# Feed-forward norm out of PSUM, head norms by reductions, the cast of x split over two engines, and the first copy of v done by ACT

**Profile.** How to read it: one execution, slowest core, us unless ns; L and a number is a source line. 1 busy time by engine, 2 the same in 40 slices (tenths; PEclk the granted TensorE clock), 3 DMA queues, 4 the chain that set the end, 5 groups by cost and what they waited for, 6 DMA issues and landing times. The chain is left out here.

```text
span 938.3 us, 28555 instructions; the slowest of 8 cores (931.1 to 938.3 us)
## 1 busy us (share of the span) xinstructions
PE 817.7 (87%) x9821; PEld 666.9 (71%) x9821; DVE 821.2 (88%) x2974; ACT 780.5 (83%) x2463; POOL 680.7 (73%) x823
## 2 busy tenths in 40 slices
PE   2689999999999999998678846899989998999885
PEld 1478888888888888886546634677777776777674
DVE  5899999999999999995259848999999999999961
ACT  3499999999999999999347834899999999989972
POOL 3789899898998998896210008889888888885750
PEclk9799999999999999999777987999999999999986
DMA  8432332333342343212000027213424243241110
GB/s 210 108 89 52 78 97 75 92 76 85 96 97 66 87 100 78 73 36 52 1 18 1 1 46 182 62 52 97 117 59 106 75 112 80 58 95 53 36 32 7
DMA packets 52682, 68.84 MB, mean 73 GB/s; under 512 B 16829, under 2 KB 37178, under 8 KB 52538
## 3 DMA queue, kind: packets, MB, share of 16 engines
q1 hardware_dynamic: 52538, 67.01, 28.1%
HBM read 35.34 MB, written 0.20 MB: 38 GB/s over the span
## 5 line engine op out<-in xcount | busy, mean ns | idle before, releaser
L639 ACT ACTIVATE f_pr<-f_pr,f_mn 128x96 f32<-128x96 f32 x672 | 242.9, 367 | 4.3 <-DVE f_mn L746 4.3
L548 POOL TENSOR_TENSOR f_qk<-f_qk,f_swap 128x512 f32<-128x512 f32 x168 | 215.3, 1282 | 14.1 <-DVE f_swap L712 14.0
L746 DVE CUSTOM_DVE_ANT_0 f_pr<-f_psS,mask,f_norms 128x96 f32<-128x96 f32 x672 | 176.2, 309 | 2.9 <-PE f_psS L837 2.1
L558 POOL TENSOR_TENSOR f_pr<-f_pr,f_rden 128x384 f32<-128x384 f32 x168 | 138.0, 827 | 29.4 <-DVE f_rden L752 28.4
L817 PE MATMUL f_psQ<-w_high,f_xs_high 128*128 128x512 f32 x252 | 121.0, 480 | 22.8 <-DVE f_swap L712 11.8
L639 ACT ACTIVATION_READ_ACCUMULATOR f_pr<-f_pr,f_mn 128x1 f32 x672 | 129.2, 192 | 0.0
L554 POOL TENSOR_TENSOR f_qk<-f_qk,f_norms 128x512 f32<-128x512 f32 x84 | 87.6, 1042 | 51.0 <-DVE f_norms L738 51.0
L708 DVE TENSOR_TENSOR f_qk<-f_psQ,f_tabs 128x512 f32<-128x512 f32 x168 | 114.7, 683 | 6.8 <-ACT f_sq L618 3.7
L845 PE MATMUL f_psTP<-eye,f_pr 128*96 128x128 f32 x672 | 103.3, 277 | 17.2 <-ACT f_prT L646 13.0
L712 DVE TENSOR_TENSOR f_swap<-f_psQ,f_tabs 128x512 f32<-128x512 f32 x168 | 114.0, 679 | 0.6 <-POOL f_qk L548 0.6
L722 DVE TENSOR_REDUCE f_ss<-f_sq 128x8 f32<-128x512 f32 x168 | 111.6, 666 | 0.0
(11 more groups left out here) (131 smaller groups left out, 1816.7 us busy)
## 6 DMA issues: line engine op xcount, KB each, us to landing
f_v_half<-f_v SPq DMA_DIRECT2D x42, 384.0 KB, 5.1
f_v_half<-f_v SPq DMA_DIRECT2D x42, 256.0 KB, 3.7
f_wstage<-in_L_ffn_Wqkv SPq DMA_DIRECT2D x24, 384.0 KB, 5.3
f_wstage<-in_L_ffn_Wqkv SPq DMA_DIRECT2D x15, 512.0 KB, 6.2
f_wo<-in_L_ffn_Wo SPq DMA_DIRECT2D x12, 512.0 KB, 6.4
f_w<-in_L_ffn_W SPq DMA_DIRECT2D x12, 341.0 KB
f_v_half<-f_v SPq DMA_DIRECT2D x30, 128.0 KB, 2.7
f_qk<-in_L_ffn_Wqkv SPq DMA_DIRECT2D x6, 256.0 KB, 9.1
```

Source lines behind the costliest of these rows:

```text
L548: nc.gpsimd.tensor_tensor(chunk, chunk, swap[:, k % 2, :], ALU.add).then_inc(rot_ready, 1)
L558: nc.gpsimd.tensor_tensor(group, group, rden[:, 4 * k:4 * k + 4].unsqueeze(2).broadcast_to([P, 4, KEYS]), ALU.mult).then_inc(p_ready, 1)
L639: last = nc.scalar.activation(pr[:, hd, :], pr[:, hd, :], ACT.Exp, scale=-1.0, bias=mn[:, hd:hd + 1], accum_out=row_sum[:, hd:hd + 1])
L746: last = nc.vector.tensor_tensor_reduce(pr[:, hd, :], S[e][:, k % SU * KEYS:(k % SU + 1) * KEYS], const["mask"][:, int(t == 0), :], norms[ ...
```

**Timings so far.**

| | us |
|---|---|
| time, median of 3 runs (range) | 940.41 (940.28 to 942.74) |
| the profiled execution: its own time | 940.08 |
| the profiled execution: span of its slowest core | 938.3 |
| PE, DVE, ACT, POOL busy in the span | 817.7, 821.2, 780.5, 680.7 |
| first phase, transposes that open tile-layers: one at 110.7, the 17th after it at 404.8 | 17.3 apart |
| second phase, the same: one at 632.6, the 13th after it at 878.7 | 18.9 apart |
| POOL, the feed-forward norm on all 128 channels (L585), 42 of them | 33.9, 807 ns each |
| POOL, the power for the root (L583), 42 | 23.8, 567 ns each |
| DVE, the squares' scaling ahead of the head norms (L727), 60 | 26.0, 433 ns each |
| DVE, copy of the shifted half out of psF (L765), 42 | 9.1, 215 ns each |

**Task.**

```python
x = x + 0.5 * ffn(layernorm(x))      # 6 layers, this change
x = x + attn(layernorm(x))           # one ALiBi attention, untouched
x = x + 0.5 * ffn(layernorm(x))      # the same 6 layers and weights again
# ffn, one of its 6 layers; x is [512, 128], 16 heads of 64, windows of 32
t = shift_tokens(x)                  # the upper 64 channels come from the token before
q, k, v = split(t @ Wqkv)            # 3 x 1024 columns
q, k = l2norm(q) * qs, l2norm(k) * ks     # over the 64 channels of each head
q, k = rotary(q), rotary(k)
x = softmax(8 * q @ k2.T, masked) @ v2 @ Wo + x      # own window and the one before
t = shift_tokens(x)
xn = (t - mean) / sqrt(var + 1e-5) * g + b
a, gate = split(xn @ W1 + b1)
x = (a * gelu(gate)) @ W2 + b2 + x
```

**Change tried.**

- Head norms: the root's three Newton instructions of DVE become two reductions. ACT writes the root three times beside the sum of squares (`cube`), DVE multiplies the four along the last axis and adds minus three roots, which ACT writes in one more small instruction. The factor -0.5 that is left over is put into the rotary tables and the mask. The clamp of the sum of squares becomes a maximum over two columns, and its scale goes into ACT's square.
- Feed-forward norm: PE brings the unshifted half into psF too (one more product with the identity); DVE takes the statistics from psF, adds epsilon, and writes the normed tile from psF (`xn`). POOL keeps the power and loses the copy, the addition and the norm.
- Cast of x: the upper 64 channels' high part is cast by DVE, the lower's by ACT; PE starts the first two terms ahead of the low part.
- v: the copy of chunk 4 out of PSUM (8 heads) goes from DVE to ACT; chunk 5 stays on DVE.
- ACT's table loads for gelu and back have places of their own in the order.
- PIPELINE has new numbers for both phases, so the order of all engines' work is another.

The diff, with the numbers of the table left out:

```diff
--- before.py
+++ after.py
@@ -18,6 +18,7 @@
 ACT = mybir.ActivationFunctionType
 AX = mybir.AxisListType.X
 EXP_AND_LN = "natural_log_exp_and_others"
+GELU = "gelu_and_others"
 
 P = 128
 NB, NT, C = 4, 512, 128
@@ -40,7 +41,7 @@
 LF = len(FCH)
 QK_SCALE = 8.0
 EPS = 1e-5
-MASKED = 1e24 * QK_SCALE * 2 ** 10
+MASKED = -0.5e24 * QK_SCALE * 2 ** 10
 HUGE = 3e38
 SQ_UP, R_UP = 2.0 ** 20, 2.0 ** 10
 H2, D2 = 16, 8
@@ -63,7 +64,7 @@
     cos, sin = np.cos(freqs).astype(f), np.sin(freqs).astype(f)
     sin[:, :DH // 2] *= f(-1.0)
     inv = (f(1.0) / scale).astype(f)
-    scale, inv = scale * f(-QK_SCALE * R_UP), inv * f(R_UP)
+    scale, inv = scale * f(0.5 * QK_SCALE * R_UP), inv * f(-0.5 * R_UP)
     tabs = np.stack([cos * scale, sin * scale, cos * inv, sin * inv], 1)
     return np.ascontiguousarray(tabs.reshape(TPS, P, 4, DH).transpose(1, 0, 2, 3)).astype(f)
 
@@ -118,138 +119,144 @@
 
 
 PIPELINE = {
...
 }
 
@@ -360,8 +367,8 @@
         sq = sb("sq", [P, 2, CH])
         qk = sb("qk", [P, 2, 4, CH])
         swap = sb("swap", [P, 2, CH])
-        ss, ssm, ln_ss, root, step_a, step_b = [sb(n, [P, 2, HEADS]) for n in (
-            "ss", "ssm", "ln_ss", "root", "step_a", "step_b")]
+        ss, cube, last_two = sb("ss", [P, 2, HEADS, 2]), sb("cube", [P, 2, HEADS, 4]), sb("last_two", [P, 2, HEADS, 2])
+        ln_ss = sb("ln_ss", [P, 2, HEADS])
         norms = sb("norms", [P, T, 2, HEADS])
         minus_half = sb("minus_half", [P, 1])
         qT = sb("qT", [P, 2, PAIRS, P])
@@ -400,7 +407,8 @@
             "half_ready", "zeroed", "set_up", "w_high_ready", "w_split")]
         v_moved = [sem(f"v_moved{n}") for n in range(2)]
         first_high, first_split = sem("first_high"), sem("first_split")
-        in_ps, xs_high_ready, xs_ready = sem("in_ps"), sem("xs_high_ready"), sem("xs_ready")
+        in_ps, xs_high_ready, xs_half_ready, xs_ready = [sem(n) for n in (
+            "in_ps", "xs_high_ready", "xs_half_ready", "xs_ready")]
         ta_ps, ta_free = sem("ta_ps"), sem("ta_free")
         qkv_ps, sq_ready, w_ready, rot_ready = [sem(n) for n in ("qkv_ps", "sq_ready", "w_ready", "rot_ready")]
         v_ready = [sem(f"v_ready{n}") for n in range(2)]
@@ -410,8 +418,8 @@
         tp_ps, tp_free = sem("tp_ps"), sem("tp_free")
         o_ps, rden_ready, o_free = [sem(n) for n in ("o_ps", "rden_ready", "o_free")]
         f_ps, f_free = sem("f_ps"), sem("f_free")
-        hb_ready, hs_ready, fst_ready, fmv_ready, fve_ready, frstd_ready, xn_ready = [sem(n) for n in (
-            "hb_ready", "hs_ready", "fst_ready", "fmv_ready", "fve_ready", "frstd_ready", "xn_ready")]
+        hb_ready, fst_ready, fmv_ready, fve_ready, frstd_ready = [sem(n) for n in (
+            "hb_ready", "fst_ready", "fmv_ready", "fve_ready", "frstd_ready")]
         block = ctx.enter_context(nc.Block())
         ident, down, carry = const["ident"], const["down"], const["carry"]
 
@@ -572,18 +580,12 @@
                     pool.wait_ge(o_free, N_OF * (g + 1))
                     if g >= 2:
                         pool.wait_ge(f_free, N_F * (g - 1))
-                    nc.gpsimd.tensor_copy(hs[:, g % 2, 0:C // 2], h_mid[:, t, 0:C // 2]).then_inc(hs_ready, 1)
                     pool.wait_ge(wf_loaded[l % SLOTS_F], N_WF * (l // SLOTS_F + 1))
                     nc.gpsimd.tensor_tensor(hb[:, g % 2, :], h_mid[:, t, :], b2[:, l % SLOTS_F, :],
                                             ALU.add).then_inc(hb_ready, 1)
                 elif part == "stats":
-                    pool.wait_ge(fmv_ready, g + 1)
-                    nc.gpsimd.tensor_scalar(fve[:], fmv[:, 1:2], EPS, None, ALU.add).then_inc(fve_ready, 1)
                     pool.wait_ge(fve_ready, g + 1)
                     nc.gpsimd.tensor_tensor(frstd[:], fve[:], minus_half[:], ALU.pow).then_inc(frstd_ready, 1)
-                    pool.wait_ge(frstd_ready, g + 1)
-                    nc.gpsimd.tensor_scalar(hs[:, g % 2, :], hs[:, g % 2, :], fmv[:, 0:1], frstd[:, 0:1],
-                                            ALU.subtract, ALU.mult).then_inc(xn_ready, 1)
             if pads:
                 pool.wait_ge(pad_loaded, pads.N_LOAD)
                 pads.spread(nc.gpsimd).then_inc(pads_ready, 1)
@@ -607,21 +609,31 @@
                 l, t = divmod(g, T)
                 if part == "in":
                     act.wait_ge(in_ps, g + 1)
-                    nc.scalar.activation(xs_high[0:64, P * t:P * (t + 1)], QKV[0][0:64, 0:P], ACT.Copy)
-                    nc.scalar.activation(xs_high[64:128, P * t + 1:P * (t + 1) + 1], QKV[0][64:128, 0:P],
+                    nc.scalar.activation(xs_high[0:64, P * t:P * (t + 1)], QKV[0][0:64, 0:P],
                                          ACT.Copy).then_inc(xs_high_ready, 1)
+                elif part == "qkv" and k == 4:
+                    act.wait_ge(qkv_ps, 6 * g + k + 1)
+                    if g >= 2:
+                        act.wait_ge(v_moved[g % 2], moved(g - 2))
+                    nc.scalar.activation(v[:, g % 2, 0:8, :], heads8(QKV[1][:, :]), ACT.Copy).then_inc(v_ready[0], 1)
                 elif part == "qkv":
                     if first and g == 0:
                         split_first(k + 2)
                     act.wait_ge(qkv_ps, 6 * g + k + 1)
                     need(act, ss_ready, 4 * g + k - 1)
-                    nc.scalar.activation(sq[:, k % 2, :], QKV[(k + 1) % 2][:, :], ACT.Square).then_inc(sq_ready, 1)
+                    nc.scalar.activation(sq[:, k % 2, :], QKV[(k + 1) % 2][:, :], ACT.Square,
+                                         scale=R_UP).then_inc(sq_ready, 1)
                 elif part == "norm":
                     n, at = slice(NH * k, NH * k + NH), NORMS * g + k + 1
                     act.wait_ge(ssm_ready, at)
-                    nc.scalar.activation(ln_ss[:, n, :], ssm[:, n, :], ACT.Ln).then_inc(ln_ss_ready, 1)
+                    nc.scalar.activation(ln_ss[:, n, :], cube[:, n, :, 0], ACT.Ln).then_inc(ln_ss_ready, 1)
                     act.wait_ge(ln_ss_ready, at)
-                    nc.scalar.activation(root[:, n, :], ln_ss[:, n, :], ACT.Exp, scale=-0.5).then_inc(root_ready, 1)
+                    need(act, norm_ready, at - 1)
+                    nc.scalar.activation(cube[:, n, :, 1:4], ln_ss[:, n, :].unsqueeze(3).broadcast_to(
+                        [P, NH, HEADS, 3]), ACT.Exp, scale=-0.5).then_inc(root_ready, 1)
+                    act.wait_ge(root_ready, 2 * at - 1)
+                    nc.scalar.activation(last_two[:, n, :, 1], cube[:, n, :, 1], ACT.Copy,
+                                         scale=-3.0).then_inc(root_ready, 1)
                 elif part == "rot":
                     act.wait_ge(ta_ps, N_TA * g + k + 1)
                     src = blocks4(TA[:, :])
@@ -653,18 +665,22 @@
                     s = l % SLOTS_F
                     nc.scalar.activation(xnT[:], FB[:, 0:P], ACT.Identity, bias=ln_b[:, s:s + 1],
                                          scale=ln_g[:, s:s + 1]).then_inc(f_free, 1)
+                elif part == "gelu_table":
+                    act.preload_act_table_set(GELU)
+                elif part == "exp_table":
+                    act.preload_act_table_set(EXP_AND_LN)
                 elif part == "gate":
                     act.wait_ge(f_ps, N_F * g + GATE + 1)
                     for c, (_, n) in enumerate(FCH):
                         last = nc.scalar.activation(gate[0:n, c, :], FB[0:n, P * c:P * (c + 1)], ACT.Gelu,
                                                     bias=b1[0:n, l % SLOTS_F, 1, c:c + 1])
                     last.then_inc(f_free, 1)
-                    act.preload_act_table_set(EXP_AND_LN)
 
         @block.vector
         def _(dve):
             nc.vector.memset(mn[:, 0:1], 0.0).then_inc(zeroed, 1)
 
+            nc.vector.memset(ss[:, :, :, 1], 1e-24 * SQ_UP)
             nc.vector.memset(kT[:, :, :, 0:WIN], 0.0)
             nc.vector.memset(v_half[0:WIN, :, 0], 0.0)
             dve.wait_ge(zeroed, 1)
@@ -686,11 +702,15 @@
             for part, k, g in program_order(T, "DVE"):
                 l, t = divmod(g, T)
                 if part == "in":
+                    dve.wait_ge(in_ps, g + 1)
+                    nc.vector.tensor_copy(xs_high[64:128, P * t + 1:P * (t + 1) + 1],
+                                          QKV[0][64:128, 0:P]).then_inc(xs_half_ready, 1)
+                    dve.wait_ge(xs_half_ready, g + 1)
+                    nc.vector.tensor_tensor(xs_low[64:128, P * t + 1:P * (t + 1) + 1], QKV[0][64:128, 0:P],
+                                            xs_high[64:128, P * t + 1:P * (t + 1) + 1], ALU.subtract)
                     dve.wait_ge(xs_high_ready, g + 1)
-                    for r, col in ((slice(0, 64), P * t), (slice(64, 128), P * t + 1)):
-                        last = nc.vector.tensor_tensor(xs_low[r, col:col + P], QKV[0][r, 0:P], xs_high[r, col:col + P],
-                                                       ALU.subtract)
-                    last.then_inc(xs_ready, 1)
```

(55 more changed lines are left out.)

203 lines of the change are left out of this document (137 added, 66 removed).

**After the run.** The kernel now needs 1.5% less time.

The changed kernel takes 926.36 us (925.31 to 927.09), against 940.35 us for the kernel before: a ratio of 0.9845, 95% interval 0.9826 to 0.9864. It is 14 us faster, where 3.6 us slower was forecast.
| | before | after |
|---|---|---|
| profiled execution, its own time | 940.08 | 926.22 |
| span of its slowest core | 938.3 | 924.4 |
| first phase: the last tile-layer opens at | 404.81 | 398.97 |
| second phase: the first tile-layer opens at | 559.40 | 551.85 |
| second phase: the last tile-layer opens at | 878.74 | 870.42 |
| from there to the end | 59.6 | 54.0 |

A forecast was written before the change was run, and what follows sets the result against it. The prediction took DVE as the bound, moving to ACT with the change; 940.4 us plus 5.5 for the first phase minus 2 for the second gave 944 us, with 933 to 953 us in 8 cases of 10.

The forecast's parts named there:

- The step that failed: First phase: ACT becomes the bound with 17.56 us of work per tile-layer, so spacing rises by 0.15 to 0.3 us.
- one small product: PE's only added work in the forecast, given no time of its own.
- DVE, about 1.2 us less per tile-layer: Net DVE saving: v copy, head norms and half copy removed; norm out of PSUM, epsilon and half a cast added.
- the three reductions: What remains on DVE of the head norms' four steps (0.43, 0.43, 0.18, 0.18 us), put at about 0.5 us.
- the norm out of PSUM with epsilon and half a cast: Work that DVE gains per tile-layer, put at about 0.7 us.
- its own term for the norms: DVE's saving on the head norms' steps per tile-layer, put at 0.7 to 1.1 us.
- The sum for the first phase: First phase: 0.15 to 0.3 us more per tile-layer over 24 tile-layers, 4 to 7 us more.
- The second phase is set by waits as well: Second phase: spacing depends on waits too; 0.1 us less per tile-layer over 18 tile-layers, -2 us.
- The chains through norm and cast get shorter: Second phase: the chain through norm, cast and feed-forward shortens by some 2 us per layer of three tiles.
- Fill and drain about even: Start and end of the kernel: about no change in time.
- The strongest way to the other side: First phase stays, its ACT work hidden in overlap; second, waiting on the layer-to-layer chain, gains 0.4 us per tile-layer: about 933 us.
- Faster by over 0.3%: Whole kernel: outcome given chance 0.30, beside 0.22 for within 0.3% and 0.48 for slower by over 0.3%.

**Why the prediction was wrong.**

The main cause of the gain is the v copy's move from DVE to ACT, in the order of work made for it and with the cast of x split over both engines. With the v copy alone put back on DVE the changed kernel took 939.0 us in place of 926.4, so that nearly the whole gain is gone; its first phase then ran at 17.56 us per tile-layer, against 17.13 with the copy on ACT. With the cast given back to ACT it took 943.8 us and its first phase ran at 17.76 us. In the kernel before, and in its order, the v copy moved alone made it slower, 948.8 us, since DVE then stood 0.92 us per tile-layer behind ACT's cast of x; with the cast split as well it took 941.7 us. DVE was busy for 98.6% of the first phase before the change, with not one wait on another engine listed there; the whole change takes 0.53 us per tile-layer off it, while ACT, which looked nearly as full, finds room. By the clock 5.8 of the 13.9 us are gained in the first phase, and 5.6 in the last tile's drain, where the shorter norms count.

The step that failed: the bound moves to ACT, whose work is 17.02 + 0.54 = 17.56 us per tile-layer, so the spacing must rise by 0.15 to 0.3 us. That ACT would become full was right: after the change it is busy for 99.1% of the first phase. The sum was wrong, since it took ACT's busy time for ACT's work. Busy time is a union in which the last 0.1 us of an instruction counts, whether the next one already runs under it or not. What the change itself puts on ACT was forecast well: the v copy 0.61, the norms 0.33 more, the cast 0.38 less, 0.57 us in all. But the instructions that the change does not touch took 0.43 us less, because more of their ends lay under the next one, so ACT's busy time rose by 0.13 us only, from 16.85 to 16.98. A smaller part, 0.17 us, is the start of the sum: 17.02 was read from one stretch of 17.40 us, and the mean of 17 tile-layers is 16.85 of 17.30. The Trainium skill, page "Perfetto Trace Analysis", section "Identifying the Most-Contended Engine", takes occupancy for a fair measure of how close the scalar engine is to its roofline; here 97.4% occupancy still took 0.57 us more of instructions in a spacing 0.17 us shorter.

What sets 17.13 us after the change is not settled. The forecast gave PE one small product and did not ask for its room, though it was the fullest engine in the row that it was read from (17.32 of 17.40 us). After the change PE is busy for 17.02 us per tile-layer, and it is so for 17.04 and 17.01 us in the kernels with 17.56 and 17.76 us of spacing, which suggests that this is its own work and that PE is a bound as near as ACT. Nor is it shown that DVE alone set the 17.30 us before: with the v copy on ACT and the cast split in the old order, DVE's work was down by 0.33 us and its wait for the cast gone, and the spacing was still 17.39.

The other points:

- DVE, about 1.2 us less per tile-layer: mis-sized. It is 0.48 us by instructions in the first phase. The four old norm steps were about as counted (1.16 us), but the three reductions take 0.71 us and not 0.5, the norm out of PSUM with epsilon and half a cast 0.85 and not 0.7, and the forecast's 1.2 needs the upper end of its own term for the norms, 0.7 to 1.1, where 0.45 was measured. In the second phase, where the norm steps come twice, it is 1.0.
- The sum for the first phase, 4 to 7 us more: measured 5.8 us less at its last opening, 2.9 of them ahead of the steady stretch that the forecast was made for.
- The second phase is set by waits as well, and gains 0.1 us per tile-layer: the reason was right, the gain did not come (18.93 to 18.91). DVE fell by 1.0 us per tile-layer there and ACT rose by 0.3, and neither moved the spacing, nor did the v copy on either engine (19.00). The chain in it after the change is mostly ACT's, one lap of it below; before it ran through PE, DVE and POOL's norm (0.24, 0.57 and 0.82 us there). What loop holds 18.9 us in both is not settled.
- The chains through norm and cast get shorter: right, and far more is at stake than the forecast gave it. With the Newton steps put back into the changed kernel the second phase took 21.46 us per tile-layer, with POOL's norm put back 21.52, in both at a granted clock of 0.92 or less; the times were 967.3 and 980.1 us. Of the Newton steps it is not their number that costs: the scaling and the first step, when they start while POOL runs an instruction, last until that ends (0.77 and 0.68 us in the mean of all of them, against 0.19 and 0.21 for the reductions in their places), and that makes 2.1 of DVE's 2.4 us more per tile-layer. In the kernel before they did so too: its scaling in the first phase, 0.585 us, ended with an instruction of POOL in all 17 tile-layers. These are losses against an order made for the short chains; they don't say what the parts would bring in an order of their own.
- Fill and drain about even: missed by 5.6 us in the drain, and by some 2.9 us in the first six tile-layers. From the last opening to the end it is 54.0 us, with 59.6 before, and the granted clock of PE there is 0.92, with 0.82. With the v copy back on DVE it stays at 54.6, with the Newton steps or POOL's norm back it is 59.0 and 59.6, at clocks of 0.84 and 0.82. So it is the shorter norms, both of them, on a stretch where the last tile is alone and each step is waited for; how much of it is the steps themselves and how much the clock was not separated.
- The strongest way to the other side named ACT's work hidden in instruction overlap, at 933 us. That was the mechanism of the first phase. Faster by over 0.3% was given a 30% chance, and its size stopped 7 us short, since it left the first phase where it was and gave the second what it didn't get.

One lap of the chain after the change, in the second phase (start, us, what; the same pieces come again 18.8 us later):

```profile
707.65 1.16 ACT f_pr L651 x6
...
713.64 1.28 ACT L669
...
716.31 1.28 ACT L671
...
719.72 0.82 PE f_psS L855 x32
```

ACT's part of it runs from 707.65 to 718.9 us, and the two table loads (L669, L671) are 2.6 of its 18.8 us.

**What to carry to other kernels.**

Before an engine is called full, compare the sum of its instructions' durations with its busy time, and look at how far apart two ready ones start (here 0.48 us for 0.60 us shown). An engine at 97% with small gaps can still take work, and an instruction moved to it is best priced at the place where it will stand: a copy with another behind it took 0.48 us of ACT, and the v copy, with a table load behind it, 0.61. Look at PE as well before one of the others is named the bound. When work is moved to an engine, ask which other instruction on it somebody waits for: the v copy on ACT delayed ACT's cast of x, DVE waited for the cast, and 0.68 us saved became 0.92 us of waiting until the cast was split. When a small instruction takes several times as long in one place as in another, look at what runs beside it: some of DVE's ended only with POOL's. In a kernel whose order is a fixed table, instructions and table have to be judged together: the new instructions in the old order cost 38 us here, the new order alone 104, and both together gained 14.

**What was not expected of the hardware.**

- The instructions on ACT overlap by about 0.12 us each when packed, and the gap that they leave when not packed is invisible as idle time: 0.70 us more of instructions came with 0.13 us more of busy time.
- DVE's small scaling (TENSOR_SCALAR) and first Newton step (SCALAR_TENSOR_TENSOR), out of SBUF into SBUF, lasted until POOL's running instruction ended: 0.38 to 1.11 us for 26 of 26 scalings in the second phase of the changed kernel with its Newton steps back. The reductions in their places (TENSOR_REDUCE) took 0.19 us under a running POOL instruction in 26 of 26.
- That made most of the 2.4 us by which DVE's busy time grew per tile-layer, and with a granted clock of 0.92 in place of 1.00 the spacing grew by 2.5 us. Six feed-forward products took 1.58 us behind PE's idle stretch and 0.67 us soon after.
